# Experts' bias in one buffer, fetched in halves, and the first down piece staged ahead

### What does this kernel compute?

```python
B, S, D = (1, 2048, 1024); I = 2048; E = 8; K = 2; LIMIT = 7.0; ALPHA = 1.702
def _swiglu(h):
    x_glu = jnp.minimum(h[..., ::2], LIMIT)
    x_lin = jnp.clip(h[..., 1::2], -LIMIT, LIMIT)
    return x_glu * jax.nn.sigmoid(ALPHA * x_glu) * (x_lin + 1.0)
...
    top_v, top_i = jax.lax.top_k(t @ gate_w + gate_b, K)
    probs = jax.nn.softmax(top_v, axis=-1)
    w = jnp.zeros((T, E), t.dtype).at[jnp.arange(T)[:, None], top_i].set(probs)
    def body(acc, ew):
        w1, b1, w2, b2, we = ew
        h = _swiglu(t @ w1 + b1)
        y = h @ w2 + b2
        return (acc + we[:, None] * y, None)
...
x = x + _layernorm(attention(_layernorm(x)) @ w_out)
x = x + _layernorm(ffn(_layernorm(x)))
```

### What was edited?

The bias has one buffer, and its row is fetched in two halves: the first once step 1 of the block has read it, the second after step 3. The freed space holds a staging place for the first down piece of the next expert; it is fetched under the same index as the first staged up piece, half a block after it. At step 0 of every block VectorE copies that piece home, or the home place onto itself, and the down product of steps 0 and 1 waits for this copy and no longer for a DMA. The order in which GpSimd issues the fetches changes with it.

```diff
-    b1_d = nc.dram_tensor("b1", [E, U * 1024], F32, kind="ExternalInput")
+    b1_d = nc.dram_tensor("b1", [2 * E, U * 512], F32, kind="ExternalInput")
...
-    wdn = [at(f"wdn{j}", [128, 2 * DW], BF16, dn0 + j * 4 * DW) for j in range(NP)]
+    wall = at("wall", [128, 7 * UW], BF16, dn0)
+    wdn = [wall[:, j * UW:(j + 1) * UW] for j in range(NP)]
     home = dn0 + NP * 4 * DW
-    wupc = at("wupc", [128, 2 * NP * UW], BF16, home)
+    wupc = wall[:, NP * UW:3 * NP * UW]
...
-    b1bc = [at(f"b1bc{i}", [128, U * 1024], F32, o + i * 4096 * U) for i in range(2)]
-    o += 2 * 4096 * U
+    assert o == dn0 + 12 * UW
+    o += 2 * UW
+    b1bc = at("b1bc", [128, U * 1024], F32, o)
+    o += 4096 * U
...
             elif tt == 8:
-                e.wait_ge(l_ok, (NB - 1) * U)
+                e.wait_ge(cd_ok, NB - 1)
...
         def stage(t, j):
             fetch(wupc[:, (NP + j) * UW:(NP + j + 1) * UW], wuc_d, sti[:, NP * t + j:NP * t + j + 1], w_most, st_in[j])
 
...
+        def stage_down(t):
+            fetch(wall[:, 6 * UW:7 * UW], wdb_d, sti[:, NP * t:NP * t + 1], w_most, sd_in)
+
+        def bias(t, h):
+            fetch(b1bc[:, h * 2048:(h + 1) * 2048], b1_d, b1i[:, 2 * t + h:2 * t + h + 1], b1_most, b1_in[h])
...
-        e.dma_start(out=b1bc[0][:, :], in_=b1_d[0:1, :].broadcast_to([128, U * 1024])).then_inc(b1_in[0], 16)
+        for h in range(2):
+            e.dma_start(out=b1bc[:, h * 2048:(h + 1) * 2048], in_=b1_d[h:h + 1, :].broadcast_to([128, U * 512])).then_inc(b1_in[h], 16)
...
         e.wait_ge(nxt_ok, 1)
         for j in range(NP):
             stage(0, j)
+        e.wait_ge(wbf_st[1], 32)
+        stage_down(0)
...
             if nb < NB:
-                if b >= 1:
-                    e.wait_ge(l_ok, b * U)
-                fetch(b1bc[nb % 2][:, :], b1_d, b1i[:, nb:nb + 1], b_most, b1_in[nb % 2])
                 e.wait_ge(up_mm, b * U + 1)
                 fetch(wupa[0][:, :], wub_d, dni[:, NP * nb:NP * nb + 1], w_most, up_in[0])
             if b >= 1:
@@ -1120,17 +1130,22 @@
             if nb < NB:
                 e.wait_ge(up_mm, b * U + 2)
                 fetch(wupa[1][:, :], wub_d, dni[:, NP * nb + 1:NP * nb + 2], w_most, up_in[1])
+                e.wait_ge(l_ok, b * U + 2)
+                bias(nb, 0)
+                if b >= 1:
+                    e.wait_ge(cd_ok, b)
+                    stage_down(b)
             if b >= 1:
                 add_rows(b - 1)
                 e.wait_ge(ye_ok, b)
-                fetch(b2bc[:, :], b2_d, b2i[:, b:b + 1], b_most, b2_in)
+                fetch(b2bc[:, :], b2_d, b2i[:, b:b + 1], b2_most, b2_in)
             if nb < NB:
-                e.wait_ge(dn_mm, b * U + 2)
-                fetch(wdn[0][:, :], wdb_d, dni[:, NP * nb:NP * nb + 1], w_most, dn_in[0])
                 if nb + 1 < NB:
                     for j in range(NP):
                         e.wait_ge(cp_ok, NP * b + j + 1)
                         stage(nb, j)
+                e.wait_ge(l_ok, nb * U)
+                bias(nb, 1)
         add_rows(NB - 1)
 
...
     def pe_down(e, m):
         b, u = divmod(m, U)
         e.wait_ge(tev_ok, turn_h(m) + 1)
-        e.wait_ge(dn_in[u // 2], 16 * (b + 1))
+        if u >= 2:
+            e.wait_ge(dn_in[1], 16 * (b + 1))
+        elif b == 0:
+            e.wait_ge(dn_in[0], 16)
+        else:
+            e.wait_ge(cd_ok, b)
         if u == 0 and b >= 1:
             e.wait_ge(ye_ok, b)
...
         e.drain()
         e.scalar_tensor_tensor(s["wr"], s["ebf"], float(NP * 128), s["skp"], OP.mult, OP.add)
         e.tensor_tensor(s["b2f"], s["ebf"], s["skp"], OP.add)
-        e.memset(s["sk2"][:, 0:2], 0.0)
-        e.tensor_tensor(s["sk2"][:, 2:NB], s["ebf"][:, 2:NB], s["ebf"][:, 0:NB - 2], OP.is_equal)
-        e.drain()
-        e.scalar_tensor_tensor(b1f[:, :], s["sk2"], float(SKIP), s["ebf"], OP.mult, OP.add)
+        e.drain()
+        for h in range(2):
+            e.tensor_scalar(b1f[:, :].rearrange("p (b h) -> p b h", h=2)[:, :, h], s["b2f"], 2.0, float(h), OP.mult, OP.add)
...
             e.wait_ge(up_mm, n + 1)
-            e.wait_ge(b1_in[b % 2], 16 * (b // 2 + 1))
-            e.tensor_tensor(g[:, :], ps[:, 0:512], b1bc[b % 2][:, u * 1024:u * 1024 + 512], OP.add).then_inc(g_ok, 1)
-            e.scalar_tensor_tensor(l[:, :], ps[:, 512:1024], 1.0, b1bc[b % 2][:, u * 1024 + 512:(u + 1) * 1024], OP.add, OP.add).then_inc(l_ok, 1)
+            e.wait_ge(b1_in[u // 2], 16 * (b + 1))
+            e.tensor_tensor(g[:, :], ps[:, 0:512], b1bc[:, u * 1024:u * 1024 + 512], OP.add).then_inc(g_ok, 1)
+            e.scalar_tensor_tensor(l[:, :], ps[:, 512:1024], 1.0, b1bc[:, u * 1024 + 512:(u + 1) * 1024], OP.add, OP.add).then_inc(l_ok, 1)
...
             e.drain()
             e.scalar_tensor_tensor(ht[n % 2][:, :], g[:, :], CSAT, l[:, :], OP.min, OP.mult).then_inc(h_ok, 1)
+            if u == 0 and b >= 1:
+                bits = masks[b // 20] >> (b % 20) if b % 20 else masks[b // 20]
+                new = bits & 1
+                away = new * (6 * UW)
+                dve_down_home(e, b, away)
+                for x in ([bits] if b % 20 else []) + [new, away]:
+                    e.free_register(e.to_reg(x))
             if u == 1 and b >= 1:
                 dve_y(e, b - 1)
             if u == 2 and b + 1 < NB:
@@ -1493,9 +1519,17 @@
     def dve_home(e, t, j, away):
         e.wait_ge(st_in[j], 16 * t)
         e.drain()
-        src = away + j * UW
-        e.tensor_copy(wupc[:, j * UW:(j + 1) * UW], wupc[:, ds(src, UW)]).then_inc(cp_ok, 1)
-        for x in ([src] if j else []) + [src * 2, src * 2 + nc.lookup_mloc(wupc.name).addr]:
+        src = away + (NP + j) * UW
+        e.tensor_copy(wupc[:, j * UW:(j + 1) * UW], wall[:, ds(src, UW)]).then_inc(cp_ok, 1)
+        for x in [src, src * 2, src * 2 + dn0]:
+            e.free_register(e.to_reg(x))
+
+    def dve_down_home(e, t, away):
+        e.wait_ge(sd_in, 16 * t)
+        e.wait_ge(dn_mm, U * t - 2)
+        e.drain()
+        e.tensor_copy(wall[:, 0:UW], wall[:, ds(away, UW)]).then_inc(cd_ok, 1)
+        for x in [away * 2, away * 2 + dn0]:
             e.free_register(e.to_reg(x))
 
     def dve_y(e, b):
@@ -1549,7 +1583,7 @@
         "wua": f(wup[:, 0:NP].reshape(E * NP * 128, UW)),
         "wuc": f(wup[:, NP:U].reshape(E * NP * 128, UW)),
         "wdn": f(wdn),
-        "b1": f(np.stack([bias(b1[:, 0::2]), bias(b1[:, 1::2])], axis=2).reshape(E, U * 1024)),
+        "b1": f(np.stack([bias(b1[:, 0::2]), bias(b1[:, 1::2])], axis=2).reshape(2 * E, U * 512)),
         "b2": f(np.asarray(L0_ffn_mlp2_b, np.float32)),
     }
     return x, shared

```

More of the change, by code:

```diff
@@ L984, in build_nc @@
     ohr = at("ohr", [128, 2 * NT * 128], BF16, spare)
-    rhs = at("rhs", [128, 2 * NT * 6 * NB], BF16, spare + 32768 + 16384)
-    x1_at = [spare + i * 4096 for i in range(8)] + [spare + 32768 + 16384 + i * 4096 for i in range(4)] + \
+    rhs = at("rhs", [128, 2 * NT * 6 * NB], BF16, spare + 32768)
+    x1_at = [spare + i * 4096 for i in range(8)] + [spare + 32768 + i * 4096 for i in range(4)] + \
         [base + i * 4096 for i in range(4)]
@@ L1001, in build_nc @@
     for n, w in (("lg", NT * E), ("oh1", NT * E), ("oh2", NT * E), ("ky", NT * E), ("ky2", NT * E), ("mx", NT), ("kx", NT),
-                 ("mx2", NT), ("kx2", NT), ("dd", NT), ("pp", NT * E), ("sk2", NB), ("chg", 40), ("cvs", NB * NP), ("pf", 2 * NT), ("bf", 2 * NT), ("rf", 2 * NT), ("ne", E),
+                 ("mx2", NT), ("kx2", NT), ("dd", NT), ("pp", NT * E), ("chg", 40), ("cvs", NB * NP), ("pf", 2 * NT), ("bf", 2 * NT), ("rf", 2 * NT), ("ne", E),
                  ("nkm", E * E), ("nbk", E), ("incl", E), ("bas", E), ("tot", 1), ("bm", NB), ("bc8", NB * E), ("pq", NB * E),
@@ L1007, in build_nc @@
     nk8 = keep("nk8", E * NTH, F32)
-    dnf, b1f = keep("dnf", NB * NP, F32), keep("b1f", NB, F32)
+    dnf, b1f = keep("dnf", NB * NP, F32), keep("b1f", 2 * NB, F32)
     whi, wmi, wlo = keep("whi", 2 * NT, BF16), keep("wmi", 2 * NT, BF16), keep("wlo", 2 * NT, BF16)
@@ L1015, in build_nc @@
     o = scr_end
-    dni, sti, mski, b1i, b2i = keep("dni", NB * NP, I32), keep("sti", NB * NP, I32), keep("mski", 2, I32), keep("b1i", NB, I32), keep("b2i", NB, I32)
+    dni, sti, mski, b1i, b2i = keep("dni", NB * NP, I32), keep("sti", NB * NP, I32), keep("mski", 2, I32), keep("b1i", 2 * NB, I32), keep("b2i", NB, I32)
     gidx, sidx, wsl = keep("gidx", NB, I32), keep("sidx", NB, I32), keep("wsl", NB, F32)
@@ L1027, in build_nc @@
     st_in, cp_ok, nxt_ok = [sem(f"st{j}_in") for j in range(NP)], sem("cp_ok"), sem("nxt_ok")
+    sd_in, cd_ok = sem("sd_in"), sem("cd_ok")
     xtm_in = [sem(f"xtm{i}_in") for i in range(2)]
@@ L1069, in pool_moe @@
     def pool_moe(e):
-        w_most, b_most = e.to_reg(E * NP * 128 - 1), e.to_reg(E - 1)
+        w_most, b1_most, b2_most = e.to_reg(E * NP * 128 - 1), e.to_reg(2 * E - 1), e.to_reg(E - 1)
         def fetch(dst, table, idx, most, done):
```

### Where does the old version spend its time?

One profiled execution on the slowest core, in us unless ns is written; L12 is line 12 of the kernel. 1 busy time (PEld: TensorE's weight loads), 2 busy tenths in 40 slices (PEclk: granted clock), 3 DMA queues, 4 the chain that ended last, 5 costly groups with the idle time before them and its releaser, 6 DMA issues.

```text
span 1907.6 us, 28941 instructions; the slowest of 8 cores (1886.5 to 1907.6 us)
## 1 busy us (share of the span) xinstructions
PE 1511.7 (79%) x8013; PEld 753.0 (39%) x8168; DVE 1190.0 (62%) x1990; ACT 733.8 (38%) x1351; POOL 620.4 (33%) x521
## 2 busy tenths in 40 slices
PE   3666888888888887638999998799899499999910
PEld 1233334444444444324444444344444244444400
DVE  5444677777776774545676665466666347667647
ACT  1243456666666666412232332133222123223223
POOL 3000000000000010003555565456555235666425
PEclk9888899999999998758999999899999799999965
DMA  9999999999999999963428658975976997622384
GB/s 188 148 118 118 127 119 145 144 144 144 143 137 136 142 149 168 278 178 89 87 47 252 135 80 243 326 212 84 304 118 185 311 219 203 190 34 40 88 291 195
DMA packets 98391, 308.11 MB, mean 162 GB/s; under 512 B 40832, under 2 KB 46976, under 8 KB 90432
## 3 DMA queue, kind: packets, MB, share of 16 engines
q0 software_dynamic: 78352, 242.63, 69.6%
q1 hardware_dynamic: 18864, 63.48, 10.4%
q10 hardware_dynamic: 1024, 0.13, 0.1%
HBM read 951.88 MB, written 116.92 MB: 560 GB/s over the span
## 4 chain that ended last, share of the span: by engine, by line
PE 28%; DMA 15%; POOL 4%; issue 4%; DVEq 3%; DVE 2%; ACT 1%; POOLq 0%; SPq 0%; ACTq 0%
PE psU L1196 17%; PE psY L1217 8%; DMA wupa<-wub,dni 7%; DMA wupc<-wuc,sti 3%; DMA wdn<-wdb,dni 3%; DVEq L1480 2%; POOL wdn L1073 1%; PE psV L1206 1%; POOL wupc L1073 1%; PE psV L1176 1%; POOL zt L1084 1%; POOL xtm L1077 1%; POOL b1bc L1073 0%; DMA b2bc<-b,b2i 0%; DVEq L1455 0%
## 5 line engine op out<-in xcount | busy, mean ns | idle before, releaser
L530 DVE TENSOR_REDUCE mxv<-psS 128x1 f32<-128x512 f32 (+1 forms) x448 | 252.2, 574 | 224.5 <-PE psS L874 150.7
L1196 PE MATMUL psU<-wupa,xfm 128*128 128x512 bf16 x1221 | 295.0, 395 | 68.7 <-DMA wupa<-wub,dni 65.3
L1232 ACT ACTIVATE gt<-gt 128x512 f32<-128x512 f32 x156 | 98.2, 630 | 602.6 <-DVE gt L1453 602.6
L725 ACT ACTIVATE attnT<-psTT 128x512 bf16<-128x512 f32 x448 | 219.5, 505 | 242.9 <-PE psTT L897 117.2
L1217 PE MATMUL psY<-wdn,hf 128*128 128x512 bf16 x1220 | 291.2, 379 | 5.2 <-ACT hf L1238 2.1
L1196 PE MATMUL psU<-wupc,xfm 128*128 128x512 bf16 x1211 | 278.2, 379 | 2.0
L1453 DVE TENSOR_TENSOR gt<-psU,b1bc 128x512 f32<-128x512 f32 x156 | 107.7, 690 | 261.7 <-PE psU L1196 258.9
L805 PE MATMUL psPP<-t1fm,wqk 128*128 128x512 bf16 x484 | 191.1, 410 | 50.5 <-DVE kaug L523 38.9
L1497 DVE COPY wupc<-wupc 128x8192 bf16 x76 | 174.5, 2296 | 61.1 <-DMA wupc<-wuc,sti 35.0
L1196 PEld LDWEIGHTS psU<-wupa,xfm 128*128 128x128 bf16 x1248 | 122.4, 101 | 211.7 <-issue 92.7
L1217 PEld LDWEIGHTS psY<-wdn,hf 128*128 128x128 bf16 x1248 | 121.5, 98 | 152.0 <-issue 6.6
(11 more groups left out here) (270 smaller groups left out, 2146.2 us busy)
## 6 DMA issues: line engine op xcount, KB each, us to landing
wub<-wua POOLq DMA_DIRECT2D x8, 4096.0 KB, 385.7
wdb<-wdn POOLq DMA_DIRECT2D x8, 4096.0 KB, 431.0
xln<-x SPq DMA_DIRECT2D x18, 512.0 KB, 14.1
zt<-xln SPq DMA_DIRECT2D x16, 512.0 KB, 13.6
x1b<-x SPq DMA_DIRECT2D x16, 512.0 KB, 13.5
zin<-zt SPq DMA_DIRECT2D x16, 512.0 KB, 13.4
y<-x1b SPq DMA_DIRECT2D x16, 512.0 KB, 2.6
xre<-x SPq DMA_DIRECT2D x14, 512.0 KB, 21.0
```

The lines of the kernel that those rows point to most:

```text
L530: e.tensor_reduce(mxv[:, m:m + 1], psS[:, b0:b0 + w], AX.X, OP.max).then_inc(mx_ok, 1)
L725: e.activation(attnT[:, (u % NA) * W + qs:(u % NA + 1) * W], psT[u % 2][:, qs:512], AF.Exp).then_inc(p_ok, 1)
L1196: mm = e.matmul(psU[n % 2][:, g * 512:(g + 1) * 512], xfm[b % 2][:, kc * B:(kc + 1) * B], w[:, w0 + kc * 1024 + g * 512:w0 + kc * 1024 + ( ...
```

### What were the times without the change?

| what | value |
|---|---|
| time of the profiled execution | 1909.13 us |
| its span (slowest core, core 6) | 1907.6 us |
| spans of the 8 cores | 1886.5 to 1907.6 us |
| granted TensorE clock over the span | 0.917 to 0.923 |
| PE busy | 1511.7 us, 79% |
| DVE busy | 1190.0 us, 62% |
| ACT busy | 733.8 us, 38% |
| POOL busy | 620.4 us, 33% |
| DMA queue that GpSimd feeds (q0) | 242.63 MB, 69.6% of 16 engines |
| chain that ended last: PE, DMA | 28%, 15% |
| line 1196 psU<-wupa: idle before it | 68.7 us, of it 65.3 us until DMA wupa<-wub,dni |
| line 1497 wupc<-wupc copies | 76, 2296 ns each |

### What happened to the run time?

Slower: a run takes 1.4% more time than it did.

The kernel after took 1965.57 us, the median of five runs (1949.55 to 2042.29). Against the kernel before, with disturbed runs left out, the ratio is 1.0145 with a 95% interval of 1.0094 to 1.0196: 1.45% slower.

A forecast was written before the change was run, and what follows sets the result against it. TensorE was taken to bound the expert stage where weights are present, DMA at changes of expert. Some 40 us saved in seven stalls, plus a few, less 4 us of held-up issues, gave net about 36 us: 1888 us, range 1866 to 1911.

The forecast's parts named there:

- TensorE is bound by the weights at changes of expert, and undisturbed blocks take 22 us: Expert stage: TensorE bounds undisturbed blocks, 22.07 us each; some 75 to 90 us are lost, almost all at changes of expert.
- A shorter burst at the change of expert is worth some 36 us: Seven changes of expert: about 6 us less stall each, some 40 us, minus 4 us for held-up issues.
- The change puts wupa0 first, drops one copy: Queue at a change of expert: wupa0 goes ahead of the bias, one 2 MB bias copy goes, 14 of 16 MB left.
- The bias as a matter of the seven changes of expert: Bias counted in the bursts at seven changes of expert: two 2 MB copies among 16 MB, one of them dropped.
- The way to the other side that was named: Short experts: staged down piece lands late, VectorE stands at its copy; held-up issues cost 1.5 us per block; about 1945 us.
- The third copy at about 4 us: 38 added VectorE copies, about 2.3 us each: little cost in undisturbed blocks; held-up GpSimd issues cost 4 us in all.

### Why was the prediction wrong?

The change was forecast to bring 36 us, to 1888 us; it cost 1.45% (ratio 1.0145, 1.0094 to 1.0196). The main cause is that the two halves of the bias row, the second above all, are issued late and behind larger transfers of the same queue. VectorE, which must add the bias before anything else can go on, waited 132.2 us for them on core 6, where the kernel before waited for no bias at all, and TensorE then stood 53.3 us for want of VectorE's products, in place of 2.1. With the second half alone issued ahead of the two staged up pieces, and nothing else changed, the time was 0.9947 of the kernel before (0.9907 to 0.9986). With the first half also moved ahead of the second up piece the wait was 12.1 us and the time 0.9857 (0.977 to 0.9944); about 19 us of that lie in a shorter final norm, which the change of order does not touch and whose cause stays open.

- **TensorE is bound by the weights at changes of expert, and undisturbed blocks take 22 us: held.** Three such blocks took 66.2 us before and 66.00 us after.
- **A shorter burst at the change of expert is worth some 36 us: the burst is shorter, but this size was not reached.** The queue moved 227.97 MB in place of 242.63, and TensorE's wait for wupa0 and wupa1 fell from 65.3 to 8.3 us. Part of this fall is only TensorE coming late: with the second half alone issued earlier the same wait is 27.9 us, still 37 us less than before. But that kernel was only 0.53% faster than the kernel before, some 10 us. With no bias fetch in the loop the time was 0.9722 of the kernel before; on its 1919.76 us there that is 53 us, which is too much for the change, as the bias rows moved by the kernel before are left out as well.
- **"The change puts wupa0 first, drops one copy": this is the step that failed.** It counted the bias in bytes and never asked when the halves land. With two buffers a row's place came free a whole block ahead: one fetch was issued at 1309.87 us, its first half was read 17.8 us later and its second half 29.0 us later. With one buffer a half can be fetched only after its last reader, step 1 or step 3. In one block on core 6 the last reader of the second half ended at 1265.46, and the product that needs the new half was done at 1280.66, 15.2 us later. In GpSimd's order the fetch stood behind two staged up pieces of 2.10 MB, at 193 GB/s 10.9 us for one of them: it was issued at 1271.40, needed some 9 us later, and landed after 12. With the second half alone moved ahead of the staged pieces, the ratio went from 1.0145 to 0.9947 and the waits at step 2 from 98.5 to 110.9 us per core to 1.2 us at most, on cores 4 to 7.
- **The bias as a matter of the seven changes of expert: wrong as well.** The prediction counted the bias only in the seven bursts. Most of the waiting is for second halves, and on core 4 twelve of thirteen of those waits are in blocks that waited for no first half. In the block on core 6 named above, DMA moved 2.51 MB, one staged piece of 16 KB rows and one block's token rows, and no bias: the expert was still the same. Here a fetch that is skipped still completed in its turn; in the kernel before, with its longer lead, no wait for it shows.
- **The way to the other side that was named was not the one taken.** It was that the staged down piece lands late and VectorE stands at its copy. That cost VectorE 2.9 us on core 6. Taking the staging out, with the bias still in halves, made the kernel slower still (1.0409), but there the direct fetch of the down piece also delays the second half, so this does not say what the staging wins by itself.
- **The third copy at about 4 us: mis-sized.** In undisturbed blocks it is free, as forecast. A third copy added to the kernel before by itself cost 0.75% (0.32 to 1.19), some 14 us. It holds up GpSimd's issues: there the mean issue of a staged up piece rose from 1070 to 1481 ns on core 6, and TensorE's wait for wupa from 65.3 to 71.9 us. How the rest of the 14 us comes about stays open.

On held-up issues the Trainium skill, "SBUF — State Buffer", "Who interferes with whom", says that a VectorE copy in a two-port mode and GpSimd contend for a shared pair of ports, which one of them holds for a whole instruction, and that a DMA that seems held up by VectorE is GpSimd being starved of port time for writing descriptors. The trace of the kernel after agrees: issues that take 0.99 us alone take 2.7 to 3.1 us beside the copy of 2.29 us.

### What carries over to other kernels?

When two buffers are made into one, write down for each fetch when its place comes free, when its value is needed, and what stands between in its queue; bytes saved say nothing about that. In a queue shared by all fetches, order them by deadline: a small fetch that the next step needs goes ahead of a large one that has a block of time. And a skipped fetch whose semaphore is waited for has the latency of whatever is ahead of it, so it needs the same lead as a real one.

### What did the runs show of the hardware that was not expected?

An indirect DMA whose indices all lie out of bounds took 12 us from its issue (1271.40) to the end of the wait for it (1283.36), while 2.51 MB of other fetches moved. The Trainium skill, "DMA: Bandwidth & Descriptors", "Two DMAs through the same engine are not ordered", says that within one queue of a DMA engine descriptors start in order; the late completion of the empty fetch agrees with that.

In the kernel before with a third copy added, VectorE's addition also shows 54.3 us of waits on core 6 whose releaser the trace calls "remote", 11 of them, the longest 6.7 us; the profile of the kernel before has none on that core. In one of them ScalarE's copy of the transposed tokens stood as well, from 1673.2 to 1678.36 us, though the trace has those transposes done by 1672.9 us. Both engines waited for TensorE, so its signal seems to have come some microseconds after its recorded end. Such waits are not peculiar to that kernel: on cores 4 to 7 they are 54.3 to 81.0 us there, 6.9 to 47.7 us in the kernel after, and 77.7 to 112.5 us in the kernel after without the staged down piece; the kernel before has 15.7 and 18.3 us on cores 1 and 3. With the third copy added, cores 4 to 7 took 27 to 36 us longer for the expert stage than in the kernel before, and cores 0 to 3, which have no such waits, 2 to 17 us. What makes them, and how much of the 14 us is theirs, was not settled.
